# Ring sizes, the lag of two thresholds, and the place of a bias in an attention and feed-forward layer on eight cores

## What was changed

The ring `PT` of exponentials gets 10 slots instead of 12, and the plan is made anew with that number (`due` has `PTR` in it). The ring `Wch` of weight pieces gets 4 slots instead of 3; a piece of `Wch` is as large as two slots of `PT`. The limits are taken 60 steps behind the last sum instead of 30, and the load of the summed row (`load_sum`) is issued at half of that lag. GpSimd adds `bo` to tiles 0 and 1 of the next block behind the third quarter (`i == 2`) of the second feed-forward matmul instead of the second, and to tiles 2 and 3 behind the next block's second output projection instead of the fourth quarter.

```diff
-PTR = 12
+PTR = 10
 QR = 3
 WR = 6
-CR = 3
+CR = 4
 OR = 4
-THR_LAG = 30
+THR_LAG = 60
...
                     if kind == "f2" and i % 2 == 1:
                         load_x1(h + 1, i - 1)
                         load_x1(h + 1, i)
-                        add_bo(h + 1, i - 1)
-                        add_bo(h + 1, i)
+                    if kind == "f2" and i == 2:
+                        add_bo(h + 1, 0)
+                        add_bo(h + 1, 1)
+                    if kind == "o" and h >= 1 and i == 1:
+                        add_bo(h, 2)
+                        add_bo(h, 3)
```

## What the kernel has to compute

```python
# x: (2, 8192, 1024), 16 heads of 64; the head split is a plain reshape,
# so 64 rows of x make one "pair block" of 1024 queries per head
Q = (x @ Wq + bq) * scale
K = (x @ Wk + bk) * scale
V = x @ Wv + bv
w = softmax(matmul(Qr, Kr))          # Qr, Kr, Vr: reshaped heads
a = matmul(w, Vr).reshape(B, L, D)
x = layernorm(x + a @ Wo + bo)
# feed-forward with ternary weights
gamma = mean(abs(W))
Wq = clip(round(W / (gamma + 1e-5)), -1, 1)    # for W1 and for W2
h = relu(x @ Wq1.T + b1)
out = h @ Wq2.T + b2
x = layernorm(x + out)
```

## Where the time went without the edit

| what | before |
|---|---|
| time, median of 3 (lowest to highest) | 2133.85 us (2133.65 to 2140.35) |
| the profiled execution's own time | 2130.05 us |
| span of the profiled core (slowest of 8) | 2128.4 us |
| spans of all cores | 2119.4 to 2128.4 us |
| mean granted TensorE clock | 0.989 to 0.992 of full |
| PE busy | 2035.8 us (96%) |
| ACT busy | 1887.0 us (89%) |
| DVE busy | 813.3 us (38%) |
| POOL busy | 114.9 us (5%) |

### Profiler output for the unedited kernel

One profiled execution on the slowest core, in us unless ns is written; L12 is line 12 of the kernel. 1 busy time (PEld: TensorE's weight loads), 2 busy tenths in 40 slices (PEclk: granted clock), 3 DMA queues, 4 the chain that ended last, 5 costly groups with the idle time before them and its releaser, 6 DMA issues.

```text
span 2128.4 us, 42566 instructions; the slowest of 8 cores (2119.4 to 2128.4 us)
## 1 busy us (share of the span) xinstructions
PE 2035.8 (96%) x17744; PEld 965.7 (45%) x17744; DVE 813.3 (38%) x1018; ACT 1887.0 (89%) x2050; POOL 114.9 (5%) x116
## 2 busy tenths in 40 slices
PE   3999999999999999999999999999999999999698
PEld 1454444444445555444455454444355454444243
DVE  1354445555684455432432212224322321224432
ACT  0699989999999999999999999999999999999100
POOL 0000110000020000010200000102100000102100
PEclk9999999999999999999999999999999999999899
DMA  9865784555865557443311112423211112322157
GB/s 165 173 144 114 133 193 122 133 117 140 206 149 158 144 159 207 138 153 106 78 41 56 41 55 95 135 95 103 43 51 46 56 58 87 135 95 80 41 172 252
DMA packets 118414, 248.26 MB, mean 117 GB/s; under 512 B 51536, under 2 KB 51792, under 8 KB 117328
## 3 DMA queue, kind: packets, MB, share of 16 engines
q1 hardware_dynamic: 113760, 224.59, 38.9%
q0 software_dynamic: 4464, 20.97, 5.0%
HBM read 218.26 MB, written 35.65 MB: 119 GB/s over the span
## 4 chain that ended last, share of the span: by engine, by line
PE 77%; ACT 9%; DMA 5%; issue 4%; DVE 3%; POOL 1%; another core or an unknown queue 0%; SPq 0%; DVEq 0%; POOLq 0%
PE psO L760 33%; PE psF L671 21%; ACT PT L796 9%; PE psS L741 8%; PE psS L737 8%; PE psS L716 4%; PE psF L716 3%; DMA Wk_sb<-Wk 1%; DVE rec L948 1%; DMA grow<-gscr 1%; DMA gscr<-gacc 1%; DMA wq<-qout 1%; DMA Wch<-W 1%; DMA x<-x 1%; DVE x L837 0%
## 5 line engine op out<-in xcount | busy, mean ns | idle before, releaser
L796 ACT ACTIVATE PT<-psS 128x1024 bf16<-128x1024 f32 x2048 | 1885.5, 1060 | 90.3 <-PE psS L741 86.6
L760 PE MATMUL psO<-PT,V 64*128 64x512 bf16 x8192 | 1294.7, 377 | 3.3 <-DVE o_sb L941 2.3
L737 PE MATMUL psS<-Q,K 64*128 64x512 bf16 x2048 | 772.2, 377 | 17.4 <-ACT PT L796 14.1
L741 PE MATMUL psS<-Q,K 64*128 64x512 bf16 x2048 | 771.9, 377 | 0.0
L760 PEld LDWEIGHTS psO<-PT,V 64*128 64x128 bf16 x8192 | 436.7, 94 | 455.8 <-PE psO L760 95.5
L737 PEld LDWEIGHTS psS<-Q,K 64*128 64x128 bf16 x2048 | 191.0, 93 | 227.7 <-ACT PT L796 145.7
L671 PE MATMUL psF<-x1T,ring 64*128 64x512 bf16 x1536 | 269.9, 376 | 0.1
L671 PE MATMUL psF<-ring,hT 64*128 64x512 bf16 x1536 | 260.2, 376 | 2.3 <-DMA ring<-wq 1.8
L948 DVE RECIPROCAL rec<-o_sb 64x128 f32<-64x128 f32 x256 | 215.8, 903 | 4.6
L741 PEld LDWEIGHTS psS<-Q,K 64*128 64x128 bf16 x2048 | 191.1, 93 | 53.5 <-issue 1.3
L840 DVE TENSOR_SCALAR hT<-psF,b1c 128x512 bf16<-128x512 f32 x106 | 74.7, 746 | 331.6 <-PE psF L671 321.3
(11 more groups left out here) (68 smaller groups left out, 768.2 us busy)
## 6 DMA issues: line engine op xcount, KB each, us to landing
ring<-wq SPq DMA_DIRECT2D x192, 512.0 KB, 3.8
Wch<-W SPq DMA_DIRECT2D x128, 512.0 KB, 6.8
wq<-qout SPq DMA_DIRECT2D x64, 256.0 KB, 6.8
Q<-qs SPq DMA_DIRECT2D x64, 128.0 KB, 4.3
x<-x POOLq DMA_DIRECT2D x16, 512.0 KB, 7.0
y<-x SPq DMA_DIRECT2D x16, 512.0 KB, 3.7
xT<-xT POOLq DMA_DIRECT2D x4, 1024.0 KB, 35.4
qs<-stg SPq DMA_DIRECT2D x32, 128.0 KB, 3.9
```

Of the source, the lines that this page charges most:

```text
L737: mm = e.matmul(psS[:, at:at + 512], K[0:64, g * 128:g * 128 + 128], Q[0:64, q:q + 512], start=True, stop=True, tile_position=(0, 0))
L741: e.matmul(psS[:, at + 512:at + 1024], K[64:128, g * 128:g * 128 + 128], Q[64:128, q:q + 512], start=True, stop=True, tile_position=(64, 0 ...
L760: return e.matmul(psO[:, half * 512:half * 512 + 512], V[lo:lo + 64, v:v + 128], PT[lo:lo + 64, at:at + 512], start=(g == 0 and first and ...
L796: e.activation(PT[:, (s % PTR) * 1024:(s % PTR) * 1024 + 1024], psS[:, (s % 2) * 1024:(s % 2) * 1024 + 1024], AF.Exp, scale=SOFT_SCALE)._w ...
```

## On the chip

The edit hardly moved the run time (-0.28%).

| what | before | with the change |
|---|---|---|
| time, median of 13 runs each | 2136.77 us | 2130.81 us |
| ratio, with its 95% interval | | 0.9972 (0.9962 to 0.9983) |
| the profiled execution's own time | 2130.05 us | 2129.96 us |
| its span, slowest of 8 cores | 2128.4 us | 2128.4 us |

The change makes the kernel faster by 0.28%, which is 2136.77 - 2130.81 = 6.0 us. The two profiled executions do not differ: that of before was a quick one, 6.7 us under the median of its runs.

The account below looks back on a forecast made before the run. The prediction took ScalarE's exponentials to bound the kernel during attention. Gaps of 1.76 + 4.62 + 2.52 = 8.9 us were to go, so 2133.85 - 8.9 is about 2125 us, range 2116 to 2134 us.

Parts of the forecast that it names:

- 8.9 us: Forecast gain in ScalarE's row during attention: gaps of 1.76, 4.62 and 2.52 us all go.
- The case called likeliest: Whole kernel: the change makes it faster by over 0.3%, chance 0.64.
- the case within 0.3%: Whole kernel: the time stays within 0.3% of the time before, chance 0.25.
- ScalarE sets the pace, so only gaps in its row count: Attention: 225 exponentials run gapless, one every 0.918 us; only gaps taken out of or put into ScalarE's row move the end.
- Thirty more steps of lag are about 27 us: Early attention, summed row: at 0.918 us a step, the added lag far exceeds the 5.3 us VectorE waited.
- Most of the 6.4 us of early gaps go: ScalarE near 260 to 280 us: most of the 1.76 and 4.62 us gaps go, through longer lag and a fourth slot.
- The 2.52 us at 1032 us go: ScalarE's gap behind GpSimd's 8.93 us input wait and 4.65 us bias addition goes once the inverse deviation stops queueing.
- No bytes and no instructions are added: Whole kernel: nothing is added in bytes or instructions beside the 8.9 us of gaps summed as gain.
- The strongest way to a slower kernel: Value matmuls after accumulator changes: one 0.918 us step lost in half of 32 rounds, 15 us, giving about 2140 us; slower 0.11.

## Review

### Why the prediction was right

The prediction was 2125 us, in a range of 2116 to 2134 us. Measured were 2130.81 us against 2136.77 us, a gain of 6.0 us where 8.9 us were forecast. The case called likeliest, faster by over 0.3%, was missed by a little: 0.28% (0.17 to 0.38%) lies in the case within 0.3%, which had a chance of 0.25.

**The main cause of the gain**, as far as one part can be named, is that VectorE no longer stands still early for the summed row, the sum of the weights' magnitudes that goes out to memory and comes back. It waited 5.3 to 9.0 us for it on the eight cores of the kernel before, and 3.0 to 13.8 us in a second profile of that part of the program; the emptying of TensorE's accumulators queued behind it, and ScalarE, which sets the pace, ran out of scores. With the lag raised from 30 to 60 steps and nothing else changed, the kernel took 0.9977 of the time before (0.9968 to 0.9986), which is 4.9 us beside the 6.0 us of the whole change. But in the whole change the lag is not the only thing that removes this wait. The plan made anew with ten exponentials takes the last sum 10 steps earlier, so that the row is asked for ahead of the crowd of weight loads near 250 us instead of behind it; with ten exponentials alone it came back in 8.2 to 15.2 us on the eight cores instead of 18.1 to 22.7 us, and VectorE waited 2.0 us at most. So the whole change with the lag put back still measured 0.9980 (0.9970 to 0.9990): the two ways to the same gain overlap and do not add. In the stretch from 245 to 310 us, ScalarE's gaps are 10.2 us (mean of two profiles each) with the old plan and the old lag, 7.3 us with the old plan and the long lag, and 6.5 and 6.7 us with both rings changed, at the short and the long lag. The direction is the same each time; these differences are little larger than the 3 us by which two profiles of the same program part scatter.

Point by point:

- *ScalarE sets the pace, so only gaps in its row count.* Right: over 72 cores of nine profiles a core's span less these gaps stays within 2104.0 to 2110.6 us, while the gaps run from 8.5 to 27.5 us. The plans that add 9 to 11 us of gaps near 620 and 1040 us are slower, and the lag alone, which takes gaps out, is faster. Waits of VectorE that did not reach ScalarE cost nothing that shows: four weight pieces instead of three, with ten exponentials, took its 12.1 us of waits to quantize away, and the time did not fall (1.0016 beside 1.0011).
- *Thirty more steps of lag are about 27 us, far beyond the 5.3 us by which the row came late.* The conclusion holds, the size does not. The load of the row is itself issued at half of the lag, so only 15 of the 30 added steps lie between its issue and the limits: VectorE came for the row 10.4 to 15.7 us after its issue before, and 25.3 to 25.4 us after the change. The row took 18.1 to 22.7 us and 13.5 to 17.7 us.
- *Most of the 6.4 us of early gaps go, by the lag and by the fourth weight piece.* The lag takes the wait for the row away, as said. But most of the gaps did not go: the stretch keeps about 6 us, at 251 us in the whole change, or near 301 us with the lag alone, where VectorE waited 10.00 us for a weight piece instead. The fourth piece showed no gain in time; the gap near 251 us comes with it (on all eight cores with four pieces and ten exponentials, on one with three).
- *The 2.52 us at 1032 us go, since the inverse deviation no longer queues behind the bias.* The mechanism is right, its size was misjudged twice. With the old plan the later bias alone is worth nothing that can be measured (0.9995, 0.9984 to 1.0007): that gap stood on only some of the cores, 1.0 us in the mean. With the new plan it is decisive: without it the otherwise whole change took 1.0015 instead of 0.9972 times the time before, because the sums of a round then stand right behind the normalization that waits for the inverse deviation, and ScalarE has gaps of 7.4 us there instead of 2.0 us.
- *No bytes and no instructions are added, so the sum has no new wait.* This step failed. The diff changes a constant that the host's plan reads, and the order of nearly every step moves with it. Ten exponentials alone cost 0.11% (0.01 to 0.20%). The group of output projection that ended at step 566 ends at 577, its normalization follows three steps behind, and the sums of a round, taken at step 582 before, are now taken at 580, behind it: gaps of 3.9 us in the mean at 620 us, where the kernel before has 0.7 us.
- *The strongest way to a slower kernel, two slots fewer in the ring of exponentials.* It was the right part to fear, for another reason: not a little at each of 32 rounds, but at two rounds where the new order puts the copy of the sums behind a normalization.

That 6.0 us lie near 8.9 us is therefore in part luck: the terms did not come in as they were summed. By the profiles the early stretch loses 2.6 us of gaps (4.1 us against the mean of two profiles), the stretches near 620 and 1040 us gain 3.2 and 1.0 us, and the one from 400 to 460 us, which the forecast left out, keeps 3.7 of 4.0 us. These add up to about nothing.

The trace pair alone would have misled. Both profiled executions took 2130 us, since that of before was a quick one, and the sum of ScalarE's gaps is 17.5 and 17.1 us. So where in the row the rest of the 6.0 us lies is not shown. A part may be that the time is the slowest core's: with four weight pieces the slowest core is 3.7 to 5.1 us above the mean core in the four kernels that have them, and with three 5.8 to 8.3 us in the others. The runs also leave open whether the rings bring anything to lag and bias: without them the change measured 0.9982 (0.9970 to 0.9995) against 0.9972 (0.9962 to 0.9983).

### What to carry to other kernels

When a constant feeds a plan that orders the work, read the new order before costing the constant: look for places where an instruction that another engine waits for has slid behind one that itself waits. An engine's program order makes a wait contagious, so a transfer's round trip is best consumed well behind its issue, and a helper engine's slow work best put behind the short result that others need. And two remedies for the same wait do not add up; measure each alone and each taken out of the whole.

### What the hardware showed that was not expected

After the change TensorE stops at the same matmul on all eight cores, for 3.05 to 6.51 us near 250 us, with no wait that the profile names. The row on core 1 in TensorE's timeline, and the row of the DMA view of that gap (246.6 to 249.7 us) for the queue that carries instructions, in transfers, MB and share:

```profile
249.68 0.82 PE L675 MATMUL psF<-Wk_sb,xT 64*128 64x512 bf16 x5 [3.05 <-issue]
```

```profile
q8 instruction: 1, 0.02, 3.2%
```

One instruction transfer falls into the gap, while 0.45 MB run on the data queue, and none falls into the 6.6 us before it or the 2.3 us behind it. On seven of the eight cores one falls into the gap, on core 5 just ahead of it. The stop goes with the fourth weight piece: among the kernels with ten exponentials it stands on 30 of 32 cores with four pieces, for 2.39 to 9.32 us, and on one of eight with three; with the old plan it stands on none. That points to TensorE waiting for its own code behind data. It is argued and not shown: with three pieces an instruction transfer falls near 250 us too, on all eight cores, and seven do not stop. The Trainium skill, in "Runtime: NRT & Kernel Launch", section "Instruction fetch mechanics", says that code is refilled in blocks of 16 KiB and that the cost of crossing from one block to the next is mostly hidden. The block size agrees with this trace (141 transfers on that queue are 2.31 MB, 16.4 KB each); if the reading is right, the cost was not hidden here.

The same transfer of the summed row took very different times on the cores, though it is only 64 KB: 15.8 to 26.3 us from issue to landing on the eight cores of one execution, that of the later bias alone, and VectorE waited between 3.0 and 13.8 us for it.
